# Token-first inputs, x in four transfers with statistics per quarter, later waits for spare loads, and early table loads in a two-layer attention and feed-forward kernel

## What was changed

The host stores x and the context with the token (or context row) first, so that each partition's data is contiguous in memory. x is loaded in four transfers of four batches with a semaphore each; VectorE takes statistics of a quarter when it has arrived and aggregates the one before. The context's transfer has one contiguous piece per row. Ten loads that the first loop does not use (the shared expert's weights, those of the quantised layer, const16, gate_w, patterns, wq1) count on a semaphore of their own, which VectorE awaits at the end of the first loop; the shared weights move from ScalarE's queue to SyncE's, and the masks go ahead of the others on ScalarE's queue. ScalarE loads the table of Sqrt right after issuing its first three transfers, again at the end of three loops, and that of Sigmoid before the quantised layer's projections. The reload of x after the experts shares the four semaphores of the first load.

```diff
--- before.py
+++ after.py
@@ -97,6 +97,13 @@
             eng.dma_start(dst, src).then_inc(loads, 16)
             N_LOADS[0] += 1
 
+        later_loads = sem("later_loads")
+        N_LATER = [0]
+
+        def load_later(eng, dst, src):
+            eng.dma_start(dst, src).then_inc(later_loads, 16)
+            N_LATER[0] += 1
+
 
         w_token = sb("w_token", [128, 384])
         w_context = sb("w_context", [CD, 256])
@@ -138,7 +145,7 @@
         q4_ready = sem("q4_ready")
         q4_transposed = sem("q4_transposed")
         expert_w_loaded = [sem(f"expert_w_loaded_{slot}") for slot in range(SLOTS)]
-        x_loaded = sem("x_loaded")
+        x_arrived = [sem(f"x_arrived_{q}") for q in range(4)]
         ctx_loaded = sem("ctx_loaded")
 
         vector_chain = sem("vector_chain")
@@ -186,33 +193,35 @@
         with nc.Block(no_gpsimd_drain=True) as block:
             @block.sync
             def _(sp):
-                sp.dma_start(x_all[:, :, :], d["x"].rearrange("b t d -> t b d")).then_inc(x_loaded, 16)
+                for q in range(4):
+                    sp.dma_start(x_all[:, 4 * q:4 * q + 4, :], d["x"][:, 4 * q:4 * q + 4, :]).then_inc(x_arrived[q], 16)
                 load(sp, const[:, :], d["const"])
                 load(sp, columns[:, :], d["columns"])
                 load(sp, w_token[:, :], d["w_token"])
                 load(sp, w_context[:, :], d["w_context"])
                 load(sp, w_out[:, :], d["w_out"])
                 load(sp, bias_out[:, :], d["bias_out"].rearrange("(a n) -> a n", a=1).to_broadcast([128, 128]))
+                load_later(sp, shared_up[:, :, :], d["shared_up"])
+                load_later(sp, shared_down[:, :, :], d["shared_down"])
                 for m, name in enumerate(("w_gate", "w_up")):
-                    load(sp, wq4_in[:, m, :].rearrange("p (c i) -> p c i", c=NQ),
-                         d[name].rearrange("(c p) i -> p c i", p=128))
-                load(sp, wq4_in[:, 2, :], d["w_down"])
+                    load_later(sp, wq4_in[:, m, :].rearrange("p (c i) -> p c i", c=NQ),
+                               d[name].rearrange("(c p) i -> p c i", p=128))
+                load_later(sp, wq4_in[:, 2, :], d["w_down"])
                 for e in range(SLOTS):
                     sp.dma_start(w_slots[:, e], d["expert_w"][e]).then_inc(expert_w_loaded[e], 16)
 
             @block.scalar
             def _(act):
-                act.dma_start(context[:, :, :], d["context"].rearrange("b k d -> k b d")).then_inc(ctx_loaded, 16)
+                act.dma_start(context[:, :, :], d["context"]).then_inc(ctx_loaded, 16)
                 act.dma_start(context_t[:, :, :], d["context_t"]).then_inc(keys1_loaded, 16)
                 act.dma_start(wkv1[:, :], d["wkv1"]).then_inc(keys1_loaded, 16)
-                load(act, const16[:, :], d["const16"])
-                load(act, patterns[:, :], d["patterns"])
-                load(act, wq1[:, :], d["wq1"])
-                load(act, gate_w[:, :], d["gate_w"])
-                load(act, shared_up[:, :, :], d["shared_up"])
-                load(act, shared_down[:, :, :], d["shared_down"])
+                nc.scalar.preload_act_table(ACT.Sqrt)
                 load(act, mask_q8[:, :], d["mask_q"])
                 load(act, mask_k8[:, :], d["mask_k"].rearrange("(a n) -> a n", a=1))
+                load_later(act, const16[:, :], d["const16"])
+                load_later(act, gate_w[:, :], d["gate_w"])
+                load_later(act, patterns[:, :], d["patterns"])
+                load_later(act, wq1[:, :], d["wq1"])
                 for n in range(3):
                     act.wait_ge(keys1_projected, n + 1)
                     nc.scalar.copy(keys1_flat[:, n * 512:min(n * 512 + 512, NB * CK)],
@@ -238,14 +247,19 @@
             @block.vector
             def _(dve):
                 dve.wait_ge(memory_set, 4)
-                dve.wait_ge(x_loaded, 16)
-                for b in range(NB):
-                    nc.vector.bn_stats(bn[:, b, :], x_all[:, b, :]).then_inc(bn_done, 1)
+                for q in range(4):
+                    dve.wait_ge(x_arrived[q], 16)
+                    for b in range(4 * q, 4 * q + 4):
+                        nc.vector.bn_stats(bn[:, b, :], x_all[:, b, :]).then_inc(bn_done, 1)
+                    if q:
+                        dve.wait_ge(bn_done, 4 * q)
+                        for b in range(4 * q - 4, 4 * q):
+                            nc.vector.bn_aggr(moments[:, b, :], bn[:, b, :])
                 dve.wait_ge(ctx_loaded, 16)
                 for b in range(NB):
                     nc.vector.bn_stats(bn[0:CK, NB + b, :], context[:, b, :]).then_inc(bn_done, 1)
                 dve.wait_ge(bn_done, 2 * NB)
-                for b in range(2 * NB):
+                for b in range(NB - 4, 2 * NB):
                     p = 128 if b < NB else CK
                     last = nc.vector.bn_aggr(moments[0:p, b, :], bn[0:p, b, :])
                 link(dve, last)
@@ -342,6 +356,7 @@
                                                 op=ALU.add).then_inc(a1_sums_ready, 1)
 
                 skewed(dve, NB, 4, step, unroll=2)
+                dve.wait_ge(later_loads, 16 * N_LATER[0])
                 dve.wait_ge(a1_norms_ready, 1)
                 link(dve, nc.vector.tensor_scalar(norms[:, :, :], norms[:, :, :], RMS_EPS, None, ALU.max))
                 nc.vector.reciprocal(inv_norms[:, :, :], norms[:, :, :])
@@ -976,7 +992,6 @@
         e_down_ready = sem("e_down_ready")
         e_weighed = sem("e_weighed")
         e_scattered = sem("e_scattered")
-        x_reloaded = [sem(f"x_reloaded_{q}") for q in range(4)]
         e_pool_turns = sem("e_pool_turns")
 
         onehot = sb("onehot", [128, 2, NB, 128], F16)
@@ -1004,7 +1019,7 @@
                 sp.wait_ge(e_scattered, 32 * NE)
                 for q in range(4):
                     sp.dma_start(x_all[:, 4 * q:4 * q + 4, :], d["sums"][q * QT:(q + 1) * QT].rearrange(
-                        "(b t) c -> t b c", b=4)).then_inc(x_reloaded[q], 16)
+                        "(b t) c -> t b c", b=4)).then_inc(x_arrived[q], 16)
 
             @block.gpsimd
             def _(pool):
@@ -1355,12 +1371,13 @@
                                              ).then_inc(c_weights_ready, 1)
 
                 skewed(act, NB, 4, step, unroll=2)
+                nc.scalar.preload_act_table(ACT.Sqrt)
                 batched_rstd(3, None, act, NB)
 
             @block.vector
             def _(dve):
                 for q in range(4):
-                    dve.wait_ge(x_reloaded[q], 16)
+                    dve.wait_ge(x_arrived[q], 32)
                     for b in range(4 * q, 4 * q + 4):
                         nc.vector.bn_stats(bn[:, b, :], x_all[:, b, :]).then_inc(c_bn_done, 1)
                     if q:
@@ -1552,6 +1569,7 @@
             def _(act):
                 act.wait_ge(shift_ready, 4)
                 normed(nc.scalar, rstd, shift)
+                nc.scalar.preload_act_table(ACT.Sigmoid)
                 act.wait_ge(d_factor_ready, PX + 1)
                 for q in range(4):
                     act.wait_ge(d_transposed, q + 1)
@@ -1749,7 +1767,7 @@
         return np.ascontiguousarray(w.reshape(-1, 128, w.shape[1]).transpose(1, 0, 2))
 
     arrays = {
-        "x": a["x"], "context": a["ctx_768"], "context_t": a["ctx_768"].transpose(2, 0, 1),
+        "x": a["x"].transpose(1, 0, 2), "context": a["ctx_768"].transpose(1, 0, 2), "context_t": a["ctx_768"].transpose(2, 0, 1),
         "mask_k": a["mask_BxS2_bk0"].reshape(-1), "mask_q": a["mask_BxS_bk0"].T,
         "const": const, "const16": const16, "patterns": patterns, "columns": columns,
         "w_token": np.concatenate([a["L0_xattn_Wq"], a["L0_xattn_Wlkv"]]).T,
```

## What the kernel has to compute

```python
x = x + _L0_xattn_ref(ctx_768, _layernorm(x, axis=-1), mask_BxS2_bk0, ...)
x = x + _L0_ffn_ref(_layernorm(x, axis=-1), L0_ffn_gate_w, L0_ffn_Wg, ...)
x = x + _L1_xattn_ref(_layernorm(x, axis=-1), ctx_768, mask_BxS_bk0, L1_xattn_Wq, L1_xattn_Wkv)
x = x + _L1_ffn_ref(_layernorm(x, axis=-1), L1_ffn_w_gate, L1_ffn_w_up, L1_ffn_w_down)
...
def _layernorm(x, axis=-1, eps=1e-05):
    m = jnp.mean(x, axis=axis, keepdims=True)
    v = jnp.var(x, axis=axis, keepdims=True)
    return (x - m) / jnp.sqrt(v + eps)
```

## Where the time went without the edit

| | |
|---|---|
| device time, median of 3 runs | 584.65 us (582.56 to 586.37) |
| span of the profiled execution | 583.4 us |
| TensorE busy | 418.5 us (72%) |
| VectorE busy | 352.9 us (60%) |
| ScalarE busy | 237.3 us (41%) |
| GpSimd busy | 159.3 us (27%) |
| SyncE/ScalarE transfer queues q1 and q10 | 15437 packets, 20.86 MB |
| start of the first loop's first instruction | 22.22 us |
| last engine to start in the first loop (GpSimd) | 29.44 us |

### One profiled run, no edit

The page is one execution under the profiler, slowest core; times in us unless marked ns, Lnnn a source line. Parts: engine busy times, 40 slices in busy tenths (PEclk is TensorE's granted clock), DMA queues, the critical chain, the costliest instruction groups (busy, mean ns, idle before and its releaser), DMA issues. The chain is left out here.

```text
span 583.4 us, 9569 instructions
## 1 busy us (share of the span) xinstructions
PE 418.5 (72%) x2686; PEld 304.4 (52%) x2686; DVE 352.9 (60%) x1263; ACT 237.3 (41%) x489; POOL 159.3 (27%) x224
## 2 busy tenths in 40 slices
PE   2289599999966675399999999059888873950007
PEld 1165356566664453388888887035666663420007
DVE  1569323333337778755777752467877756689952
ACT  1267344444451000022222222045777774697322
POOL 1066322221000000125677776401212200013220
PEclk9589655555555979589999999557999997995559
DMA  9600000000002001124555542220000000000002
GB/s 240 247 0 1 0 2 0 0 0 1 1 0 81 0 0 51 33 74 139 146 147 147 147 94 30 26 69 1 3 0 0 0 1 2 0 1 0 0 0 73
DMA packets 21092, 25.61 MB, mean 44 GB/s; under 512 B 3500, under 2 KB 17773, under 8 KB 21069
## 3 DMA queue, kind: packets, MB, share of 16 engines
q1 hardware_dynamic: 12960, 19.19, 10.1%
q0 software_dynamic: 5632, 4.46, 5.3%
q10 hardware_dynamic: 2477, 1.67, 1.1%
HBM read 19.94 MB, written 5.37 MB: 43 GB/s over the span
## 5 line engine op out<-in xcount | busy, mean ns | idle before, releaser
L1021 POOL DMA_INDIRECT stage<-rows,gather_list x32 | 31.8, 993 | 121.0 <-issue 92.5
L1061 PE MATMUL bank<-stage,gate_all 128*128 128x256 f32 x256 | 60.4, 391 | 0.5 <-ACT stage L1112 0.5
L1031 POOL DMA_INDIRECT sums<-stage,scatter_list x32 | 51.0, 1594 | 17.4 <-issue 17.4
L1061 PEld LDWEIGHTS bank<-stage,gate_all 128*128 128x128 f32 x256 | 49.2, 197 | 7.3 <-ACT stage L1112 0.9
L1546 PE MATMUL bank<-wq,sig_all 128*128 128x128 f32 x96 | 12.4, 296 | 48.2 <-ACT sig_all L1597 48.2
L1126 DVE TENSOR_SCALAR onehot<-const,low 128x128 f16<-128x128 bf16 x256 | 44.4, 270 | 0.4 <-PEq L757 0.4
L1102 ACT ACTIVATE stage<-bank 128x512 f32<-128x512 f32 x32 | 19.1, 597 | 57.3 <-PE bank L1061 57.3
L1342 ACT COPY wT<-bank 77x512 f32<-77x512 f32 x64 | 32.9, 587 | 19.6 <-PE bank L1313 19.6
L1546 PEld LDWEIGHTS bank<-wq,sig_all 128*128 128x128 f32 x96 | 12.2, 212 | 49.0 <-ACT sig_all L1597 49.0
L1399 DVE TENSOR_REDUCE stage<-bank 128x4 f32<-128x308 f32 x64 | 28.7, 470 | 14.6 <-PE bank L1274 14.6
L1045 PE MATMUL bank<-gate_all,stage 128*128 128x128 f32 x256 | 35.6, 282 | 0.8 <-DVE stage L1120 0.6
(11 more groups left out here) (240 smaller groups left out, 980.0 us busy)
## 6 DMA issues: line engine op xcount, KB each, us to landing
gate_all<-in_expert_w SPq DMA_DIRECT2D x16, 768.0 KB, 5.4
rows<-rows_all SPq DMA_DIRECT2D x1, 1152.0 KB, 5.4
sums<-x_all SPq DMA_DIRECT2D x1, 1024.0 KB, 5.0
x_all<-sums SPq DMA_DIRECT2D x4, 256.0 KB, 3.4
out<-x_all SPq DMA_DIRECT2D x4, 256.0 KB, 2.3
stage<-rows,gather_list POOLq DMA_INDIRECT x32
sums<-stage,scatter_list POOLq DMA_INDIRECT x32
sig_all<-in_context ACTq DMA_DIRECT2D x1, 462.0 KB
```

The source lines that it names most:

```text
L1021: nc.gpsimd.indirect_dma_start(gathered[(u + 1) % 2][:, m, :], None, d["rows"], bass.IndirectOffsetOnAxis(gather_list[:, m:m + 1], 0)).the ...
L1031: nc.gpsimd.indirect_dma_start(d["sums"], bass.IndirectOffsetOnAxis(scatter_list[:, u, m:m + 1], 0), weighed[u][:, m, :], None, compute_op ...
L1061: last = nc.tensor.matmul(bank[1 + s + 2 * which][:, k * 256:(k + 1) * 256], w_slots[:, slot, which, c * 128:(c + 1) * 128], xT, start=Tru ...
```

## Timing with the edit

Run time went down by 0.55%.

The changed kernel takes 580.16 us (median of 7 runs, 577.7 to 582.11) against 583.17 us (median of 7, 581.99 to 586.37): a ratio of 0.9945 with a 95% interval of 0.9918 to 0.9972. It is faster by about 3 us, half a per cent, and the interval leaves out 1. The forecast was 579.4 us. The profiled execution spans 580.2 us where that of before spans 583.4.

A forecast was written before the change was run, and what follows sets the result against it. Until the first loop nothing overlaps: arrivals, set by bandwidth and order, and one serial chain bound that stretch. 584.65 less 4 for the start and 1.3 for Sigmoid's table load gives about 579.4 us, range 576.0 to 584.5.

The forecast's parts named there:

- both terms: The forecast's two gains: 4 us at the start and 1.3 us from Sigmoid's table load in the quantised layer.
- the arrivals: Before the first loop: larger pieces and quarter-wise statistics end x's statistics near 9 to 10 us, opening 5 to 6 earlier.
- A second step: Ahead of the first Sqrt: the key projection on ScalarE, with inputs a little earlier, ends at about 13.5 us.
- GpSimd's start-up: First loop, 7.2 us from opening to GpSimd's first addition: if fixed, all gain passes; if it hangs on transfers, half is lost.
- the term for the start: Up to GpSimd's start in the first loop: 4 us gained, from an opening 5 to 6 us earlier.
- the Sigmoid table: Quantised layer: its 1.28 us load leaves the path of ScalarE, which works without a gap from there on.
- The other early table loads: Loads ahead of the Sqrts: they replace ones that ended before their Sqrt was released, and give nothing.
- The deferred loads: Loads moved back in the queues: still issued long before their use.

## Review

### Why the prediction was right in total and wrong in its terms

The forecast was 579.4 us: 4 us gained at the start and 1.3 us in the quantised layer, 5.3 in all. Measured were 580.16 us, a gain of 3.0 us (0.55%). The way was right and the time lies inside the range of 576.0 to 584.5, but both terms were too large. That the two times lie so close is in part luck: the forecast started from 584.65 us, the median of 3 runs of the kernel before, and the median of 7 was 583.17, which makes up 1.5 us.

**The main cause of the gain** is the earlier opening of the first loop over the batches: 19.43 us instead of 22.25, which GpSimd passes on as 2.33 us and of which 1.85 us are left at 163 us. It comes from VectorE's statistics running while the later quarters of x arrive: behind the last of them 0.84 us of statistics of x are left instead of 3.19, and 20 aggregations instead of 32 follow those of the context (1.42 us instead of 2.21). With x in quarters and nothing else of the change the loop opened at 21.14 and the kernel took 582.43 us, 0.9984 of before; with the whole change except the contiguous layout of x and the context it opened at 19.85 and took 581.65 us, 0.9966. One profile each gives 1.1 us of the opening for the quarters and 0.4 for the contiguous layout, of which nothing is left at the end of the first loop (58.31 against 58.28). The 1.3 us between the two are put down to the loads moved to other places in the queues; that was argued and not tested alone. TensorE's clock is not the cause at the start: it was 0.50 in the first loop before, until about 34 us, and 1.00 in the changed kernel, but with only Sigmoid's table loaded late again it was 0.50 from 20 to 32 us, and the loop ended at 58.24 us all the same, against 58.28.

**Step that failed: the arrivals.** The prediction had the statistics of x done by 9 to 10 us and the loop open at 16 to 17, since larger pieces would come sooner. The third quarter of x came at 10.87 us and the fourth by 11.94, where the whole of x had come at 11.88 before, and the statistics of x ended at 12.78. Larger pieces did not raise the rate: 2.69 MB had moved by 12 us before, 2.68 after. With every other load held back until x had landed, the last quarter still came at 11.44 us: 2.1 MB for x, the context, its transposed copy and wkv, at 220 to 282 GB/s, take until 10 us and a little more. Neither the shape of x's pieces nor thinning what follows brought the arrival forward; whether fewer bytes in that first group would, or a higher rate for them, was not tested. The opening was to come 5 to 6 us earlier and came 2.8 us earlier.

A second step would have stopped it as well. The key projection and ScalarE's copies of it, which stand ahead of the Sqrt, were put to end at about 13.5 us; the copies had ended at 14.83 before, and ended at 16.02 after, as wkv came 1 us later. From the Sqrt to the opening it takes 2.1 us (17.37 to 19.43), so even with the statistics done at 10 us the loop could have opened at about 18 at the earliest, by an estimate from these rows.

**Step left open by the prediction: GpSimd's start-up.** The question was whether the 7.2 us between the opening and GpSimd's first addition are fixed or hang on the transfers, in which case half the gain would go. They are nearly fixed: 7.2 us before and 7.7 after, where the loop opens into more traffic, so that 0.5 of 2.8 us were lost and the term for the start, forecast as 4 us, measured 2.3 us. That it is GpSimd's first elementwise operation and not the entry of the block was shown by giving it one behind its memsets at 3 us: its first addition then followed the opening by 0.4 us, the first loop ended 5.4 us earlier than in the changed kernel (52.86 against 58.28), and the kernel took 577.9 us, 0.988 of before (0.9823 to 0.9937, 4 runs) where the change alone took 0.9945. The two intervals overlap a little, so the gain is sure at the first loop and only likely in the whole time. The same idle time stands in the quantised layer, where an elementwise product follows an all-reduce and a cast: 7.02 us after, 7.09 before, with no transfers there. The Trainium skill (GPSIMD Engine Reference, section 2.1 Instruction dispatch) states that the first call of a freshly loaded GpSimd kernel pays about 6 us with no instruction visible in the profile. The traces agree in size and look, with 5.9 to 7.2 us of idle time where no traffic runs, and up to 11.0 us under full traffic; that it is such a load is not shown by any run.

**Step that failed: the Sigmoid table.** The prediction gave the whole 1.28 us of the load, as ScalarE works without a gap behind it. The load did leave ScalarE's path, but the layer waits for GpSimd. Counted from the gate's all-reduce, the next all-reduce starts at 12.42 us with the early load (504.21 to 516.63) and 13.08 with the late one (506.00 to 519.08), 0.66 us sooner, because VectorE's maxima now set that pace and not ScalarE. There it meets VectorE's clamp of the third sigmoid and takes 2.38 us instead of 0.35, and the cast behind it ends at 16.51 us instead of 15.26; the product starts 7.02 us behind the cast in both. Of these 1.25 us 1.08 come back behind the product, where the next all-reduce follows by 5.91 us instead of 6.99. From the gate's to the product's all-reduce it was 33.78 to 33.86 us in three kernels with the late load and 33.87 to 34.19 in four with the early one: nothing gained. The Trainium skill (SBUF — State Buffer, SBUF: two separate sides) states that a GpSimd operation and a VectorE one that uses both of its ports share a port pair under an exclusive lock, so that whichever starts first blocks the other for its whole length. The rows agree, 2.36 us of clamps beside an all-reduce of 2.38 us that start within 0.02 us of each other, and an all-reduce of 0.35 us in every kernel where they do not meet; which ports the clamp uses they do not show.

**Steps that held.** The other early table loads gave nothing: the first Sqrt waited for VectorE's variance in both kernels, by 4.05 us before and 1.35 us after, that ahead of the experts by 1.65 us in both, and that ahead of the quantised layer by 2.1 us in both. The deferred loads cost nothing at the end of the first loop: VectorE, which awaits them there, did not have to wait.

**What no term had: the clock.** In the experts the changed kernel's execution was 2.89 us shorter, in the quantised layer 2.02 us longer, mostly in code whose work is the same. TensorE's clock rises from 1.2 to 2.4 GHz about 10 us behind the first gather before and 8 after, and about 3 us behind the start of the last matmuls before and 6 after. Over all seven kernels' profiles the experts' stage took 132.1 to 135.0 us, the time from the last all-reduce to the first store 9.5 to 10.6 us, and the clock rose 3 to 6 us behind the start of the last matmuls, with TensorE busy without a gap. With the router and the second attention these shifts sum to 1.35 us of the 3.2 us between the two profiled executions. That they follow from the moved starting times was not tested; what is shown is that they stand beside the clock's rises and that each is nearly as large as the gain. That the total came close to the forecast owes something to them: without them the start alone gives 1.9 to 2.3 us.

### What to carry to other kernels

Give GpSimd its first elementwise operation while it would idle anyway: a start-up of 7 us that the profile shows only as "issue" can be hidden with one instruction, which brought GpSimd's first addition 7.2 us forward, where shaving the chain ahead of it brought 2.3. Before promising an earlier arrival, add up the bytes that go out with the wanted tensor and divide by the rate in the profile: here 2.1 MB at about 250 GB/s, from 2 us on, said 10 us at the earliest. And a load taken off one engine's path counts only if the stage waits for that engine; read what ended the wait at the next meeting point of the engines, and what the earlier finish will collide with.

### What was not expected of the hardware

GpSimd's idle time ahead of a first elementwise operation was longest where the transfers were busiest. In the first loop it is counted from the opening, elsewhere from the end of GpSimd's instruction before it:

| where | start-up, us | DMA share in that stretch |
|---|---|---|
| quantised layer, after | 7.02 | 0.00 |
| first loop, before | 7.2 | 0.20 |
| first loop, kernel before with x in quarters and nothing else | 6.9 | 0.42 |
| first loop, changed kernel with the old layout | 7.4 | 0.53 |
| first loop, changed kernel with Sigmoid's table loaded late | 7.8 | 0.54 |
| first loop, changed | 7.7 | 0.56 |
| first loop, changed kernel with all other loads held until x had landed | 8.2 | 1.00 |
| first block, changed kernel with an early operation on GpSimd | 11.0 | 1.03 |

Below a share of 0.6 the two do not go in step: 6.9 to 7.8 us scatter there. Holding the loads back, which moved the traffic behind the opening and raised the share to 1.00, took it to 8.2 us, and the 11.0 us stand at another place of the kernel; so that the transfers stretch the start-up is likely, by one profile each, and how is open.

It is paid both ways. In the quantised layer the all-reduce behind a product follows it by 5.91 to 6.42 us where VectorE had been done long before, and in the changed kernel that wait is exposed: VectorE had its maxima at 534.76, the all-reduce came at 538.16.
